# Two graph layers over a dense 8192 x 8192 adjacency on one core: strip ends, opening, transfers and last phase in another order

## The chip, the cores and the metric

One Trainium2 chip, one core. The time is the device time of one execution in microseconds (us), the median of the runs given.

## The reference

Two layers with a residual each, on 8192 nodes with 64 features. `adj` is dense float32 with about 17 non-zero entries in a row of 8192.

```python
# layer 0
h = relu(layernorm(x))
deg = sum(adj, axis=1);  neigh = adj @ h / (deg + 1)
x = x + concat([h, neigh], -1) @ W.T
# layer 1
h = relu(layernorm(x));  support = h @ weight
mask = adj != 0;  rank = cumsum(mask, axis=1);  deg = rank[:, -1:]
k = minimum(deg, 100);  pos = rank - (deg - k)
w = mask * where(pos > 0, 0.5 ** (k - pos), 0)
x = x + w @ support + bias
```

Layer 1 needs every node's output of layer 0, and both need `adj`, 256 MB of it. The weight `w` of an entry depends on how many non-zero entries follow it in its row, so it can be made as soon as the entry has been read.

## The kernel before, in words

**Tiling.** `adj` is read once, in 8 strips of 1024 destination nodes; a strip is 16 groups, a group is 4 tiles of 128 source nodes by 1024 destinations. A group is 2 MB of float32 and sits in one of four slots of `adj`. Rows and columns are reversed on the host, so that "how many follow" is "how many came before" in this order. Groups are numbered n = 0 to 127; strip s begins with n = 16 s.

**First phase, group n.** VectorE makes `mask` of the whole group (L850, ring of 3) and adds the group into `deg_acc` (L863); both run ahead of TensorE, the mask by two groups. TensorE does, in this order: `totals(n+1)`, 8 matmuls that count the non-zeros per tile (L374, into `tot`); then for each tile k: `rank(n,k,0)`, `l0(n,k)`, `rank(n,k,1)` (L387 into `rank_a`/`rank_b`; L409, adj @ h in float32, into `l`). ScalarE copies `tot` to `before` (L600), and two 4 KB transfers (L607, `put_before`) write these counts into row 0 of the mask, which `rank(n,0,0)` needs. ScalarE turns each rank into a code (L617, Relu to uint8), written to HBM at the end of the group ("stored" group, 0.5 MB), or into a bf16 weight (L614), which TensorE multiplies with `support` at once ("direct" group, L424). Only groups whose source nodes already have their `support` can be direct; `DIRECT_GROUPS` says how many groups at the end of each strip are. The first `PE_SUMS` groups get their row sums from TensorE (L405) instead of VectorE.

**Strip end.** After a strip's 16 groups its layer 0 is finished inside the next strip: `degree` (PE L471, DVE L890), `agg` (L483), then on VectorE `x1_sum` (sum and layernorm statistics) and `h1_part` (L915), then on TensorE `h1t` (transposes, L439), `support` (L446) and `own` (L500, L504). `ht` and `linear` need only `h` and run earlier. The tables `end_at` and `early_at`, one on each engine, say after which (group, tile) or group each part stands: engines run their own list in order, and semaphores connect the lists.

**Opening.** h = relu(layernorm(x)) is made in five pieces q of 8, 8, 16, 16, 16 tiles: `centre`, squares, `variance` on VectorE, `std` (Sqrt, L643) on ScalarE, then `root` (L779) and h on VectorE. `squares_at` and `x_std_at` place ScalarE's parts; a list at the end of VectorE's function places the pieces between the masks.

**Second phase.** For each stored group, last strip's part included, SP reads its 0.5 MB of codes back, VectorE and ScalarE decode 2560 and 1536 of 4096 columns (L994, L737) and TensorE does 8 matmuls with `support` (L567). The strip ends' last one (`end_late`) runs inside it. The codes use the four `adj` slots.

**Queues.** SP's queue: all loads of x, `adj` (each group as two halves, the first when `l0` has done half of the slot's old group), parameters, stores and reads of codes. ScalarE's queue: `put_before`. GpSimd's: output.

Of the kernel before, what the change touches and what calls it, by code (L numbers as in the profile page):

```python
# [31 lines left out]
P = 128  # L32
# [7 lines left out]
HALVES = 2  # L40
# [8 lines left out]
PE_SUMS = 5  # L49
SQUARES_FROM = 2  # L50
SUPPORTS_AT = 10
DVE_SHARE = 2560


DIRECT_GROUPS = (0, 2, 4, 6, 8, 10, 11, 12)


def build_program(nc, x_t, adj_t, rows_t, w_t, weight, bias, out_t):
# [36 lines left out]
    with ExitStack() as ctx:  # L95
# [30 lines left out]
        st = sb("st", [P, 11, 16], F32)  # L126
# [32 lines left out]
        code_in = [sem(f"code_in{g}") for g in range(SLOTS)]  # L159
# [9 lines left out]
        h_ready = sem("h_ready")  # L169
        squares_ready = sem("squares_ready")  # L170
# [49 lines left out]
        LN_STEPS = 9  # L220

        def temporaries(count):

            room = support[:].rearrange("p t f -> p (t f)").bitcast(F32)
            return [room[:, q * count * F:(q + 1) * count * F].rearrange("p (t f) -> p t f", f=F) for q in range(2)]


# [7 lines left out]
        def _(sp):  # L235
            half_cols = [slice(h * GROUP * STRIP // HALVES, (h + 1) * GROUP * STRIP // HALVES) for h in range(HALVES)]

            def load(n, half):
                sp.dma_start(adj[:, n % SLOTS, half_cols[half]], adj_groups[n][:, half_cols[half]]
                             ).then_inc(adj_in[n % SLOTS], 16)  # L240

            for q, (t0, t1) in enumerate(pieces):
                sp.dma_start(x_all[:, t0:t1, :], x_t[:, t0:t1, :]).then_inc(x_in[q], 16)
                if q < SLOTS:
                    for half in range(HALVES):
                        load(q, half)

            sp.wait_ge(consts, 1)
            for half in range(2):
                rows = halves[half]  # L250
                sp.dma_start(w1[rows, half, :], w_t[0:F, :]).then_inc(par_in, 16)
                sp.dma_start(w2[rows, half, :], w_t[F:2 * F, :]).then_inc(par_in, 16)
                sp.dma_start(wn[rows, half, :], weight).then_inc(par_in, 16)
                sp.dma_start(bias_col[rows, :], bias.unsqueeze(1)).then_inc(par_in, 16)

# [15 lines left out]
            for n in range(SLOTS, total):  # L271
                old = n - SLOTS
                sp.wait_ge(mask_ready, old + 1)
                if old >= PE_SUMS:
                    sp.wait_ge(deg_added, old + 1 - PE_SUMS)
                for half in range(HALVES):
# [4 lines left out]
                s = n // groups  # L281
                if s and n % groups == SUPPORTS_AT:
                    first_supports(s - 1)
                if n % groups == groups // 2:
# [4 lines left out]
            for n in range(total - SLOTS, total):  # L289
                if not is_direct(n):  # L290
                    store(n)
# [4 lines left out]
            for m, (s, g) in enumerate(code_groups):  # L296
                slot = m % SLOTS
                if m < SLOTS:
                    last = total - SLOTS + slot + 1
                    sp.wait_ge(mask_ready, last)  # L300
                    sp.wait_ge(deg_added, last - PE_SUMS)
                    sp.wait_ge(l0_done, HALVES * last)
                else:
                    sp.wait_ge(dec_dve, m - SLOTS + 1)
                    if m >= 2 * SLOTS:
                        sp.wait_ge(dec_act, m + 1 - 2 * SLOTS)
                sp.dma_start(adj[:, slot, 0:STRIP].bitcast(U8), codes[stored_before[s] + g]).then_inc(code_in[slot], 16)
                if m == groups - 1:
                    first_supports(strips - 1)

# [7 lines left out]
        def _(pool):  # L318
# [21 lines left out]
            link(nc.gpsimd.memset(here[:, 0:1], 0.0))  # L340

# [3 lines left out]
            link(nc.gpsimd.memset(ones[:], 1.0))  # L345
# [19 lines left out]
        def _(pe):  # L365
# [25 lines left out]
            def l0(n, k):  # L391
                s, g = divmod(n, groups)
                tau = g * GROUP + k
                if k % (GROUP // HALVES) == 0:
                    pe.wait_ge(adj_in[n % SLOTS], 16 * (HALVES * (n // SLOTS) + 1 + k // (GROUP // HALVES)))
# [15 lines left out]
                if k % (GROUP // HALVES) == GROUP // HALVES - 1:  # L411
# [24 lines left out]
            def transposes(nodes):  # L436

                for t in range(0, TILES, 2):
                    ins = nc.tensor.matmul(e0_ps[:, in_pair(t)], nodes[:, t:t + 2, :].rearrange("p t f -> p (t f)"), ident[:],  # L439
                                           start=True, stop=True)  # L440
# [54 lines left out]
            def end_own(e):  # L495
# [6 lines left out]
                for t in range(TILES // 2):  # L502
                    both = t_a[:, 2 * t:2 * t + 2, :].rearrange("p t f -> p (t f)")
                    ins = nc.tensor.matmul(e0_ps[:, in_half(t)], both, ident[:], start=e == 0, stop=True,  # L504
# [7 lines left out]
            totals(0)  # L512
            waiting = []
            for n in range(total):
                s, g = divmod(n, groups)
                if n + 1 < total:
                    totals(n + 1)
                for k in range(GROUP):
                    rank(n, k, 0)
                    l0(n, k)  # L520
                    rank(n, k, 1)
                    for t in waiting:
# [14 lines left out]
            end_late = {0: [end_agg], 7: [end_h1t], 9: [end_support, end_own]}  # L537
# [10 lines left out]
            end_degree(e_last)  # L548
            for m, (s, g) in enumerate(code_groups):
                slot = m % SLOTS  # L550
# [8 lines left out]
                pe.wait_ge(dec_dve, m + 1)  # L559
                if m >= SLOTS:  # L560
                    pe.wait_ge(dec_act, m + 1 - SLOTS)
                if s == 0 and g == TILES // GROUP - 1:
                    pe.wait_ge(lo_done, strips)
                w = adj[:, slot, 2 * STRIP:4 * STRIP].bitcast(BF16)
# [28 lines left out]
        def _(act):  # L593
# [8 lines left out]
            def put_before(n):  # L602

                act.wait_ge(before_ready, n + 1)
                for c in range(2):
                    row = F * c + n % groups * GROUP
                    act.dma_start(mask[0:1, n % RING, :, chunks[c]], before[row:row + GROUP, n % RING, :]  # L607
                                  ).then_inc(before_in[n % RING], 16)

            def relu(n, k, c):  # L610
                step = 2 * (GROUP * n + k) + c
                act.wait_ge(rank_done, step + 1)
                if is_direct(n):
                    nc.scalar.activation(w_direct[:, k % 2, chunks[c]].bitcast(I16), rank_ps[c][:], ACT.Relu, scale=CODE_UNIT  # L614
                                         ).then_inc(relu_done, 1)
# [12 lines left out]
            def neigh_copy(e):  # L628
                act.wait_ge(l0_done, HALVES * groups * (e + 1))
# [32 lines left out]
            def piece_squares(q):  # L662
                count = pieces[q][1] - pieces[q][0]
                centred, squares = temporaries(count)

                act.wait_ge(dve_step, q * LN_STEPS - (q - SQUARES_FROM) + 3)
                nc.scalar.activation(squares, centred, ACT.Square).then_inc(squares_ready, 1)

            def piece_std(q):
                std(q + 1, pieces[q][1] - pieces[q][0])  # L670

            end_at = {(0, 1): [partial_copy], (0, 2): [rank_v_copy], (2, 0): [x1_std], (3, 0): [h1t_copy],
# [364 lines left out]
```

## Time and profile before

| | |
|---|---|
| median of 3 runs (us) | 1237.28 (1235.81 to 1239.63) |
| the profiled execution: its own time, its span | 1239.74, 1237.9 |
| TensorE, VectorE, ScalarE busy | 93%, 85%, 64% |
| mean granted TensorE clock | 0.991 |
| moved | 355.75 MB, 287 GB/s |

Times within the trace count from the start of the span. A matmul's duration in the rows is pipelined with its neighbours; the step from one group's first matmul to the next one's is the pace.

### The profile page before, as it was taken

The page shows a single profiled execution, that of the slowest core. Times are in us where ns is not written, and L with a number is a line of the kernel's source. Part 1 is how long each engine was busy: PE and PEld are TensorE (multiplying, and loading weights), DVE is VectorE, ACT ScalarE, POOL GpSimd, SP SyncE. Part 2 cuts the span into 40 slices and gives each one's busy share as a digit, 9 for nine tenths or more (in the row PEclk, how much of TensorE's full clock was granted, in tenths as well). Part 3 has the DMA queues.
Part 4 walks back from the last instruction along what each step waited for, and adds up shares of the span by engine and source line. Part 5 has one row for each costly group of instructions (what it writes and reads, how often), then busy time and mean ns, then how long its engine had stood idle before and what let it go on. Part 6 is the DMA issues. An engine that isn't in the chain of part 4 may idle for free.

```text
span 1237.9 us, 18368 instructions
## 1 busy us (share of the span) xinstructions
PE 1149.6 (93%) x7252; PEld 488.2 (39%) x7252; DVE 1046.5 (85%) x569; ACT 792.6 (64%) x1312; POOL 15.4 (1%) x32
## 2 busy tenths in 40 slices
PE   1889998999899989999999999998999899989998
PEld 0333343334333433443344434443444344544443
DVE  3459979998989799979988888889888988788776
ACT  1456746776676657665766666666666666658774
POOL 2000000000000000000000000000000000000000
PEclk9999989999999999999999999999999999999999
DMA  8579978998899689968987888788877887258784
GB/s 342 171 249 341 398 253 307 364 386 288 302 370 380 235 285 371 352 236 289 342 312 252 292 305 279 249 284 291 291 263 238 312 277 247 103 194 320 261 301 164
DMA packets 64068, 355.75 MB, mean 287 GB/s; under 512 B 8752, under 2 KB 9776, under 8 KB 31216
## 3 DMA queue, kind: packets, MB, share of 16 engines
q1 hardware_dynamic: 61376, 351.69, 80.6%
q0 software_dynamic: 560, 1.84, 0.5%
q8 instruction: 58, 0.95, 0.3%
q10 hardware_dynamic: 2048, 1.05, 0.3%
q14 instruction: 26, 0.21, 0.0%
HBM read 312.05 MB, written 41.42 MB: 286 GB/s over the span
## 4 chain that ended last, share of the span: by engine, by line
PE 68%; DVE 12%; ACT 8%; DMA 5%; issue 5%; ACTq 2%; POOL 1%; DVEq 0%; POOLq 0%
PE l L409 23%; PE tot L374 8%; PE part L424 7%; PE rank_a L387 7%; PE rank_b L387 6%; DMA mask<-before 5%; ACT code L617 5%; PE part L567 4%; DVE deg_acc L863 3%; DVE mask L850 3%; PE rank_a L567 2%; PE rank_b L567 2%; ACTq L607 2%; PE e L439 1%; PE e L446 1%
## 5 line engine op out<-in xcount | busy, mean ns | idle before, releaser
L409 PE MATMUL l<-adj,h_all 128*64 128x512 f32 x2048 | 531.0, 598 | 0.0
L863 DVE TENSOR_TENSOR deg_acc<-deg_acc,adj 128x4096 f32<-128x4096 f32 x115 | 507.8, 4416 | 0.0
L850 DVE TENSOR_SCALAR mask<-adj 128x4096 bf16<-128x4096 f32 x128 | 293.2, 2291 | 76.3 <-PE rank_b L387 59.7
L617 ACT ACTIVATE code<-rank_b 128x512 uint8<-128x512 f32 x300 | 179.7, 599 | 129.4 <-PE rank_b L387 82.7
L387 PE MATMUL rank_a<-mask,here 128*64 128x512 bf16 x1024 | 202.0, 390 | 22.7 <-DMA mask<-before 9.5
L387 PE MATMUL rank_b<-mask,here 128*64 128x512 bf16 x1024 | 199.2, 384 | 7.6 <-ACT code L617 2.7
L617 ACT ACTIVATE code<-rank_a 128x512 uint8<-128x512 f32 x300 | 178.3, 594 | 39.7 <-PE rank_a L387 39.0
L614 ACT ACTIVATE w_direct<-rank_b 128x512 int16<-128x512 f32 x212 | 126.6, 597 | 90.7 <-PE rank_b L387 81.8
L409 PEld LDWEIGHTS l<-adj,h_all 128*64 128x64 f32 x2048 | 146.9, 138 | 81.6 <-issue 14.1
L374 PE MATMUL tot<-mask,later 128*64 128x512 bf16 x1024 | 136.3, 389 | 31.8 <-POOLq L352 20.6
L387 PEld LDWEIGHTS rank_b<-mask,here 128*64 128x64 bf16 x1024 | 58.9, 109 | 220.1 <-ACT code L617 112.2
L600 ACT ACTIVATE before<-tot 128x512 bf16<-128x512 f32 x128 | 76.4, 597 | 106.6 <-PE tot L374 106.0
L614 ACT ACTIVATE w_direct<-rank_a 128x512 int16<-128x512 f32 x212 | 126.2, 595 | 22.0 <-PE rank_a L387 11.1
L424 PE MATMUL part<-w_direct,support 128*64 128x512 bf16 x848 | 126.8, 379 | 0.0
L737 ACT ACTIVATE adj<-adj 128x1536 int16<-128x1536 uint8 x71 | 102.1, 1476 | 35.8 <-DMA adj<-codes 27.2
L994 DVE TENSOR_SCALAR adj<-adj 128x2560 int16<-128x2560 uint8 (+1 forms) x75 | 111.2, 1529 | 9.2 <-DMA adj<-codes 7.6
L387 PEld LDWEIGHTS rank_a<-mask,here 128*64 128x64 bf16 x1024 | 58.3, 109 | 143.2 <-ACT code L617 84.0
L374 PEld LDWEIGHTS tot<-mask,later 128*64 128x64 bf16 x1024 | 57.8, 112 | 90.4 <-POOLq L352 20.6
L424 PEld LDWEIGHTS part<-w_direct,support 128*64 128x64 f16 x848 | 48.2, 110 | 76.1 <-ACT w_direct L614 35.9
L567 PE MATMUL rank_a<-adj,support 128*128 128x512 bf16 x164 | 62.2, 379 | 4.9 <-DVE adj L994 4.9
L567 PE MATMUL rank_b<-adj,support 128*128 128x512 bf16 x164 | 62.2, 379 | 0.0
L567 PE MATMUL part<-adj,support 128*128 128x512 bf16 x272 | 60.6, 379 | 1.2 <-DVE adj L994 1.2
(109 smaller groups left out, 489.4 us busy)
## 6 DMA issues: line engine op xcount, KB each, us to landing
adj<-adj_t SPq DMA_DIRECT2D x256, 1024.0 KB, 6.2
codes<-code SPq DMA_DIRECT2D x75, 512.0 KB, 7.9
adj<-codes SPq DMA_DIRECT2D x75, 512.0 KB, 4.6
mask<-before ACTq DMA_DIRECT2D x256, 4.0 KB
adj_v<-rows_t SPq DMA_DIRECT2D x8, 256.0 KB, 8.1
x_all<-x_t SPq DMA_DIRECT2D x3, 512.0 KB, 17.8
out_t<-t_a POOLq DMA_DIRECT2D x4, 256.0 KB, 3.3
out_t<-t_c POOLq DMA_DIRECT2D x3, 256.0 KB, 3.3
```

The source lines that it names most:

```text
L374: ins = nc.tensor.matmul(tot_ps[halves[c], :], later[:, tiles - 1 - tau:2 * tiles - 1 - tau], mask[:, n % RING, k, chunks[c]], start=tau = ...
L387: ins = nc.tensor.matmul(rank_ps[c][rows, :], here[:, rows], mask[:, n % RING, k, chunks[c]], start=True, stop=True, skip_group_check=True)
L409: ins = nc.tensor.matmul(l0_ps[halves[c], :], h_all[:, place(tau), :], adj[:, n % SLOTS, cols], start=tau == 0, stop=True, skip_group_chec ...
L424: ins = nc.tensor.matmul(part_ps[rows, chunks[c]], support[:, place(tau), rows], w_direct[:, t % 2, chunks[c]], start=opening, stop=True, ...
L567: ins = nc.tensor.matmul(o_ps[s % 2][c], support[:, place(g * GROUP + k), :], w[:, k * STRIP + c * CHUNK:k * STRIP + (c + 1) * CHUNK], sta ...
L600: nc.scalar.activation(before[:, n % RING, :], tot_ps[:], ACT.Copy).then_inc(before_ready, 1)
L614: nc.scalar.activation(w_direct[:, k % 2, chunks[c]].bitcast(I16), rank_ps[c][:], ACT.Relu, scale=CODE_UNIT).then_inc(relu_done, 1)
L617: nc.scalar.activation(code[:, stored_index(n) % RING, k, chunks[c]], rank_ps[c][:], ACT.Relu).then_inc(relu_done, 1)
L737: nc.scalar.activation(adj[:, slot, 2 * STRIP:4 * STRIP].bitcast(I16)[:, cols], adj[:, slot, 0:STRIP].bitcast(U8)[:, cols], ACT.Copy, scal ...
L850: nc.vector.tensor_scalar(mask[:, n % RING].rearrange("p k i -> p (k i)"), adj[:, n % SLOTS, :], 0.0, None, ALU.not_equal).then_inc(mask_r ...
L863: nc.vector.tensor_tensor(deg_acc[:], deg_acc[:], adj[:, n % SLOTS, :], ALU.add).then_inc(deg_added, 1)
L994: nc.vector.tensor_scalar(adj[:, slot, 2 * STRIP:4 * STRIP].bitcast(I16)[:, cols], adj[:, slot, 0:STRIP].bitcast(U8)[:, cols], CODE_UNIT, ...
```

## The change

1. **Transfers.** A group is loaded by one 2 MB transfer instead of two of 1 MB, issued by ScalarE at the end of its group n (for group n+4); `put_before` moves from ScalarE's queue to SP's, in front of the store of the codes of the same group.
2. **Opening.** x comes in ahead of most of `adj`; GpSimd signals `here` and `later` (consts 1) before the other constants (consts 2); all squares are ScalarE's, those and the stds of pieces 0 to 2 stand ahead of its first rank; group 0 has two `l0` ahead of its first rank; `totals(n+1)` stands inside group n for n below 3; `PE_SUMS` 5 to 3. `piece_st` gives the pieces columns of their own.
3. **Strip ends.** `degree` within the strip itself (after (15, 2) on TensorE, last group on VectorE), `agg` after (0, 0) instead of (0, 2), x1_sum and h1_part one group earlier, `h1t` after (2, 0) instead of (2, 3), `support` and `own` after (2, 2) and (2, 3) instead of (3, 1); `ht`, `linear` 2 to 3 tiles earlier.
4. **Transposes** (`ht`, `h1t`, four each time) use TensorE's transpose instruction instead of a matmul with the identity.
5. **Second phase.** Nine code rooms instead of four, cut out of `code`, `deg_acc`, `adj` and `mask`; groups 4 and 5 are decoded whole by ScalarE, 0 to 3, 6 and 7 whole by VectorE; the last strip's `h1t` stands after product 4 instead of 7, `support` and `own` after 6 instead of 9. `DIRECT_GROUPS` has 12 instead of 11 for strip 6, so 74 groups are stored instead of 75.

All masks are VectorE's, as before.

```diff
-PE_SUMS = 5
+PE_SUMS = 3
+CODE_SLOTS = 9
+DVE_DECODES = (0, 1, 2, 3, 6, 7)
+ACT_DECODES = (4, 5)
-DIRECT_GROUPS = (0, 2, 4, 6, 8, 10, 11, 12)
+DIRECT_GROUPS = (0, 2, 4, 6, 8, 10, 12, 12)
 # SP
+            load_x(0); load_x(1); load_x(2); load(0); load_x(3); load(1); load_x(4); load(2); load(3)
+            sp.wait_ge(consts, 2)
...
-            for n in range(SLOTS, total):
-                old = n - SLOTS
-                sp.wait_ge(mask_ready, old + 1)
-                ...
-                for half in range(HALVES):
-                    sp.wait_ge(l0_done, HALVES * old + half + 1)
-                    load(n, half)
-                if not is_direct(old):
-                    store(old)
+            put_before(0)
+            for n in range(total):
+                if n + 1 < total:
+                    put_before(n + 1)
...
+                if not is_direct(n):
+                    store(n)
 # TensorE
-                    ins = nc.tensor.matmul(e0_ps[:, in_pair(t)], nodes[:, t:t + 2, :]..., ident[:], start=True, stop=True)
+                    ins = nc.tensor.transpose(e0_ps[:, in_pair(t)], nodes[:, t:t + 2, :]..., ident[:])
-            end_at = {(0, 0): [end_degree], (0, 2): [end_agg], (2, 3): [end_h1t], (3, 1): [end_support, end_own]}
-            early_at = {(13, 0): [end_ht], (14, 0): [end_linear]}
+            end_at = {(0, 0): [end_agg], (2, 0): [end_h1t], (2, 2): [end_support], (2, 3): [end_own]}
+            early_at = {(12, 1): [end_ht], (13, 1): [end_linear], (15, 2): [end_degree]}
-            end_late = {0: [end_agg], 7: [end_h1t], 9: [end_support, end_own]}
+            end_late = {4: [end_h1t], 6: [end_support, end_own]}      # end_agg ahead of product 0
 # ScalarE
+            def load(n):
+                old = n - SLOTS
+                act.wait_ge(mask_ready, old + 1)
+                if old >= PE_SUMS:
+                    act.wait_ge(deg_added, old + 1 - PE_SUMS)
+                act.wait_ge(l0_done, old + 1)
+                act.dma_start(adj[:, n % SLOTS, :], adj_groups[n]).then_inc(adj_in[n % SLOTS], 16)
...
+                if n + SLOTS < total:
+                    load(n + SLOTS)          # last in group n
-            end_late = {6: [x1_std], 9: [h1t_copy], 11: [support_hi], 13: [support_lo, own_copy]}
+            end_late = {4: [x1_std], 5: [h1t_copy], 8: [support_hi], 9: [support_lo, own_copy]}
 # VectorE
-            end_at = {0: degree, 1: x1_sum, 2: h1_part}
...
+                if s and g == 0:
+                    x1_sum(s - 1)
+                if s and g == 1:
+                    h1_part(s - 1)
+                if g == groups - 1:
+                    first_rows(s)
+                    degree(s)
                 row_sums(n + 1)
-            end_late = {1: degree, 3: x1_sum, 7: h1_part, 12: residue}
+            end_late = {3: x1_sum, 6: h1_part, 8: residue}
```

## Rows read from the trace of the kernel before

**Rows 1.** The page: busy us and shares of the engines.

```profile
PE 1149.6 (93%) x7252; PEld 488.2 (39%) x7252; DVE 1046.5 (85%) x569; ACT 792.6 (64%) x1312; POOL 15.4 (1%) x32
```

**Rows 2.** Windows: us, busy (x) of PE, PEld, DVE, ACT, POOL; clock, DMA share, GB/s.

```profile
0.00:168.30 168.30, 129.78 (x744) 51.24 (x744) 116.72 (x91) 86.04 (x157) 7.59 (x25) 0.99 0.85 306
168.30:1069.50 901.20, 861.48 (x5750) 367.06 (x5752) 803.67 (x372) 591.17 (x1059) 0.00 (x0) 0.99 0.84 293
1069.50:1237.90 168.40, 158.30 (x760) 69.88 (x756) 126.08 (x108) 115.42 (x97) 7.86 (x7) 1.00 0.69 241
```

**Rows 3.** Timeline of a stored group of strip 1 (start, duration, what).

```profile
259.58 1.03 PE L374 MATMUL tot<-mask,later 128*64 128x512 bf16 x8
...
260.42 0.33 SPq L260 DMA_DIRECT2D codes<-code  x1
...
261.28 1.19 ACTq L607 DMA_DIRECT2D mask<-before  x2
...
266.26 1.03 PE L374 MATMUL tot<-mask,later 128*64 128x512 bf16 x8
```

**Rows 4.** Chain that ended last, in the same group (start, duration, what).

```profile
261.89 5.58 DMA mask<-before
```

**Rows 5.** Windows: stored groups of strip 1, direct groups of strip 5.

```profile
225.00:260.00 35.00, 32.65 (x206) 11.62 (x202) 32.67 (x10) 25.23 (x46) 0.00 (x0) 1.00 1.00 380
740.00:780.00 40.00, 39.92 (x290) 17.18 (x288) 34.56 (x12) 26.34 (x47) 0.00 (x0) 1.00 0.84 288
```

**Rows 6.** DMA issues in 225:260 (count, KB each, median us to landing).

```profile
codes<-code SPq DMA_DIRECT2D x5, 512.0 KB, 8.5
```

**Rows 7.** Timeline of a direct group, strip 6.

```profile
888.58 1.03 PE L374 MATMUL tot<-mask,later 128*64 128x512 bf16 x8
...
896.33 1.03 PE L374 MATMUL tot<-mask,later 128*64 128x512 bf16 x8
```

**Rows 8.** Groups of instructions by line (count, busy us, mean ns, idle before).

```profile
L863 DVE TENSOR_TENSOR deg_acc<-deg_acc,adj 128x4096 f32<-128x4096 f32 x115 | 507.8, 4416 | 0.0
L850 DVE TENSOR_SCALAR mask<-adj 128x4096 bf16<-128x4096 f32 x128 | 293.2, 2291 | 76.3 <-PE rank_b L387 59.7 <-DMA adj<-adj_t 16.4
...
L737 ACT ACTIVATE adj<-adj 128x1536 int16<-128x1536 uint8 x71 | 102.1, 1476 | 35.8 <-DMA adj<-codes 27.2 <-PE rank_b L567 4.9 <-PE part L567 3.5
```

**Rows 9.** Timeline of the end of strip 1, inside strip 2.

```profile
299.69 1.95 PE L471 MATMUL e<-ones,deg_part 128*128 128x1 f32 x16
...
322.62 1.16 PE L439 MATMUL e<-ident,t_c 128*128 128x128 f32 x8 [2.34 <-DVE t_c L915]
```

**Rows 10.** Timeline of the opening.

```profile
20.65 1.92 PE L374 MATMUL tot<-mask,later 128*64 128x512 bf16 x8 [20.65 <-POOLq L352]
...
23.23 1.89 ACTq L607 DMA_DIRECT2D mask<-before  x2
...
29.68 0.64 PE L387 MATMUL rank_a<-mask,here 128*64 128x512 bf16 x2 [4.41 <-DMA mask<-before]
...
37.56 0.20 DVE L779 RECIPROCAL st<-st 128x8 f32<-128x8 f32 x1 [16.19 <-ACT st L643]
...
39.01 2.29 DVE L850 TENSOR_SCALAR mask<-adj 128x4096 bf16<-128x4096 f32 x1
```

**Rows 11.** Timeline where the second phase begins.

```profile
1080.04 0.17 DVE L890 TENSOR_SCALAR st<-e 128x8 f32<-128x8 f32 x1 [7.83 <-PE e L471]
...
1080.36 4.44 DVE L994 TENSOR_SCALAR adj<-adj 128x4096 int16<-128x4096 uint8 x2
1084.71 0.68 DVE L902 TENSOR_TENSOR t_a<-e,st 128x512 f32<-128x512 f32 x1
```

**Rows 12.** Chain: totals at the start of groups 1, 2 and 7.

```profile
41.35 1.05 PE tot L374 x8
...
54.29 1.05 PE tot L374 x8
...
104.41 0.88 PE tot L374 x8
```

More of the change, by code:

```diff
@@ L39 @@
 RING = 3
-HALVES = 2
 MAX_NEIGH = 100
@@ L158, in build_program @@
         code_out = [sem(f"code_out{g}") for g in range(RING)]
-        code_in = [sem(f"code_in{g}") for g in range(SLOTS)]
+        code_in = [sem(f"code_in{g}") for g in range(CODE_SLOTS)]
         support_v_in = sem("support_v_in")
@@ L254, in _, with put_before @@
                 sp.dma_start(bias_col[rows, :], bias.unsqueeze(1)).then_inc(par_in, 16)
+            def put_before(n):
+                sp.wait_ge(before_ready, n + 1)
+                for c in range(2):
+                    row = F * c + n % groups * GROUP
+                    sp.dma_start(mask[0:1, n % RING, :, chunks[c]], before[row:row + GROUP, n % RING, :]
+                                 ).then_inc(before_in[n % RING], 16)
             def store(n):
@@ L296, in _ @@
             for m, (s, g) in enumerate(code_groups):
[L297 to L308, printed above, removed]
+                slot = m % CODE_SLOTS
+                if m == 1:
+                    sp.wait_ge(deg_ready, strips)
+                elif 2 <= m < 7:
+                    last = total - SLOTS + (0, 1, 2, 2, 3)[m - 2]
+                    sp.wait_ge(mask_ready, last + 1)
+                    sp.wait_ge(deg_added, last + 1 - PE_SUMS)
+                    sp.wait_ge(l0_done, last + 1)
+                elif 7 <= m < CODE_SLOTS:
+                    sp.wait_ge(rank_done, 2 * tiles * strips)
+                elif m >= CODE_SLOTS:
+                    old = m - CODE_SLOTS
+                    if by_dve[old]:
+                        sp.wait_ge(dec_dve, decoded(by_dve, old))
+                    if by_act[old]:
+                        sp.wait_ge(dec_act, decoded(by_act, old))
+                if m == groups - 2:
                     first_supports(strips - 1)
+                sp.dma_start(code_rooms[slot][0], codes[stored_before[s] + g]).then_inc(code_in[slot], 16)
             last = strips - 1
@@ L600, in fetch_before, with load @@
                 nc.scalar.activation(before[:, n % RING, :], tot_ps[:], ACT.Copy).then_inc(before_ready, 1)
[L602 to L608, printed above, removed]
+            def load(n):
+                old = n - SLOTS
[4 more added lines that the diff above has]
+                act.dma_start(adj[:, n % SLOTS, :], adj_groups[n]).then_inc(adj_in[n % SLOTS], 16)
             def relu(n, k, c):
@@ L697, in _ @@
                     relu(n, k, 0)
-                    if k == 0 and n + 1 < total:
-                        put_before(n + 1)
                     relu(n, k, 1)
+                    if (k, 1) == fetch_at:
+                        fetch_before(n + 1)
                     if s == 0 and (n, k) in squares_at:
```

365 lines of the change are left out of this document (193 added, 172 removed).

## The prediction

> **What bounds the kernel now.** I read the page first [rows 1]: TensorE 93% busy, VectorE 85%. That is a mean over stages with different limits, so the windows come next [rows 2]: an opening strip of 168.3 us, strips 1 to 7 up to the last group, 901.2, and the last group with the second phase, 168.4. What sets the pace is seen inside a group. Call T the start of a group's `totals`.
>
> A *direct* group takes 896.33 - 888.58 = 7.75 us [rows 7], and TensorE is busy in 39.92 of 40 us there [rows 5]: TensorE's pace. A *stored* group takes 266.26 - 259.58 = 6.68 [rows 3]. It lacks the 16 products of a direct one; 8 matmuls of that size take some 0.86 (1.03 less the pipelined tail), so TensorE alone would need 7.75 - 1.72 = 6.0. Three others stand just above that: VectorE's mask and row sum, 2.29 + 4.42 = 6.71 [rows 8]; the DMA engines, share 1.00 at 380 GB/s [rows 5], 6.9 us for 2.62 MB; and the two small transfers `put_before`. The second of them was issued at about 261.9 and landed 5.58 later [rows 4], at T + 7.9, while the rank that needs it could start at T + 6.7 + 0.9 = T + 7.6. ScalarE spends 1.19 us on the issues too [rows 3]. So a stored group can't become much faster than 6.7, whatever is taken off one of the four. Room is elsewhere: in the opening and at the strip ends.
>
> *Strip ends.* Strips 1 to 7 hold 59 stored groups and 52 direct ones before the last group: 59 x 6.68 + 52 x 7.75 = 797. The other 104 us are ends, 14.9 a strip. TensorE's work in one is the degrees' 1.95, five sets of 1.1 (`ht`, `linear`, `agg`, `h1t`, `support`), `own` and merge 2.1: some 9.5. So 5.4 a strip is waiting, of which 2.3 show as `h1t` waiting for VectorE's L915 [rows 9].
>
> *Opening.* TensorE waits 20.65 us for GpSimd's constants, then until 29.68 for the first small transfers [rows 10]. VectorE stands 16.19 us before L779, because ScalarE's `std` of piece 1 stands behind its first ranks; so mask 2 starts at 39.01. Group 1 starts at 41.35, group 2 at 54.29, group 7 at 104.41 [rows 12]: some 10.5 a group between the last two.
>
> **The change, part by part.**
>
> *Opening.* With the stds of pieces 0 to 2 ahead of the ranks VectorE never stands there; masks 0 to 2 follow their loads. The first rank, though, needs `put_before(0)`, now on SP's queue behind 10.5 MB of loads and eight parameter loads: today's, on its own queue, came only at 29.68, about when those loads are through. I take 31.5 (30 to 33). From there: rank of group 1 at 42 (low clock as today); groups 1 and 2 hold 6.0 - 0.9 + 3.4 (row sums by TensorE) and their `totals` stand after tile 2, so the next put is issued some 8.9 after the rank and lands after 10.8. T of group 3 is then 62.7. Groups 3 to 6 at the stored pace P below, 7.1: group 7 at 91 instead of 104.4. Up to group 16: 5 P, two groups of 7.6 with `ht` and `linear`, one P, and one of 9.9 with the degrees: 158.8 against 168.3. **-9.5.**
>
> *Transfers.* ScalarE issues the 2 MB load at about T + 0.2, under its last Relu; it is queued behind nothing that is late, since VectorE's row sum of that group is a whole group old except at strip ends. SP issues the store of codes at T + 0.84, as now [rows 3], and `put_before(n+1)` after `before` is copied, at T + 1.8 and T + 2.4. What is new is what is in flight in front of the puts. Today the put has a queue of its own and still took 5.58: it waited for the large ones issued ahead of it on the other queue. Now a whole load and a store, 2.62 MB, have just been issued. A store issued at T + 0.84 lands 8.5 later in such a stage [rows 6]; a put right behind it lands at D = 9.4. By bytes: 6.9 for 2.62 MB, 1.6 (8.5 less 6.9) for issue and landing, from T + 0.2: D = 8.7. I take 9.0; from 7.9 (as now) to 9.4. The put is for the *next* group's rank, and a group's `totals` start when the group before ends, so two groups take 5.2 (a stored group without `totals`) + D: P = 7.1, against 6.68; ends of the range 6.68 (DMA, VectorE) and 7.3. In direct groups there is no store: 2.1 MB at 288/0.84 = 343 GB/s is 6.1, D = 0.2 + 6.1 + 1.6 = 7.9, needed at 8.6: no cost, 0.7 to spare. For strips 1 to 7, 58 stored groups x 0.42 = 24, less some 6 where an end's work fills the wait: **+18.**
>
> *Strip ends.* The degrees move into group 15; VectorE waits for them there (some 3.5 us, cover: its masks are two groups ahead) and starts `x1_sum` one group earlier. Following VectorE's list from the strip's first T: mask to 3.1, `x1_sum` (8 operations, 5.5) from 3.8 when `agg` is through, row sum 4.4, next mask 2.3, done at 15.9; TensorE wants that mask at 14.6. It waits 1.3 instead of 5.4 a strip; `h1t`, `support` and `own` then find their inputs. ScalarE's load of that point waits for the row sum done at 13.6, its Relus behind it, and is not late. 7 x 4.1 = 28.7, less 1 for one more direct group (7.75 for 6.68): **-27.5** (-14 to -32).
>
> *Transposes.* 16 sets of four, 1.16 a set [rows 9], each matmul in two passes. If the own form takes one pass, 0.58 is saved a set, 9 in all; if as many, nothing. Part of it lies in waits: **-4** (0 to -9).
>
> TensorE's sets take 1.16, 290 ns a transpose [rows 9]. The Trainium skill, "TensorE: Matmul & The Clock Gate", Part 4, gives about 275 ns for a bf16 transpose in its own form within a kernel; by that this term would be nearly 0, and the total 4 higher.
>
> *Second phase.* TensorE is busy in 158.3 of 168.4 [rows 2]; its only long wait there is for decode 4, behind `x1_sum`. After: VectorE has the degrees before group 127's end, then decodes 0 to 3 (2.25 each [rows 11]), x1_sum until 22 us after that group's first rank, decode 6, `h1_part` until 26. TensorE is through product 4 at 20 and waits for `h1t`, which now stands there, until 26: 5.8 of waiting instead of 3.9, and decode 5, on ScalarE (3.9 for 4096 columns by 1476 ns for 1536 [rows 8]) behind its `std`, just fits. The start costs 3.5 more. The nine rooms save nothing visible, since VectorE is held at each strip's change by the sums of the one before, not by transfers. One group fewer: -1.7. **+2** (-2 to +6).
>
> **Sum.** -9.5 + 18 - 27.5 - 4 + 2 = -21 against a span of 1237.9: 1217; its own time is 1.8 above the span and the median 2.5 below its own time, so **1216**.
>
> **Rivals.**
>
> *A, the sum above:* the put waits behind load and store, D = 9.0. For it: [rows 4], a put alone on its queue that waited 5.58.
>
> *B, the put slips in.* If a put on SP's queue goes ahead once the load is half through, D is under 8.2 and P stays 6.68, at the limit of DMA and VectorE. Then +18 and 6 of the opening go: 1216 - 24 = **1192**. Against it: today's puts, behind two loads of 1 MB, did not.
>
> The Trainium skill, "DMA: Bandwidth & Descriptors", Queues, rings and completion order, says that each DMA engine alternates between the rings of the queues a packet at a time, of some 9 to 17 descriptors; whether a 2 MB load is one packet an engine or two decides between A and B, and no row shows it.
>
> *C, slower: the put lands later still.* If load and store are served one after the other at the rate of the direct groups, 6.1 + 1.4, and a following load gets in ahead, D = 10.3, P = 7.75. That is 0.65 x 70 stored groups, x 0.85, = +39, and the direct groups lose their margin, some +5: **1260**. It decides from P = 7.5 (D = 9.7), where the gains are used up. Against it: DMA engines at 1.00 and 380 GB/s do both kinds at once.
>
> *D, nothing.* The ends' wait comes back as VectorE's degree wait (3.5 us a strip, if masks have no lead), and P = 7.1: 1216 + 24 = **1240**.
>
> **Chances.** A 0.43, B 0.27, C 0.17, D 0.13. The predicted time is A's, 1216. Range: B's 1192 is near the low end, C's price mostly above the high end, so 1190 to 1249. 0.3%, 3.7 us, is about what three runs can tell. Faster by more: A (0.41, its own range is 1200 to 1234) and B, 0.68; within: 0.12; slower: 0.20.
>
> **What would show it.** Steps of `totals`: 7.1 in stored groups of strips 1 to 3 with TensorE's rank waiting for DMA mask<-before there (B: 6.7 and no wait; C: over 7.5), 7.75 in direct ones; DMA share in those groups near 0.93 instead of 1.00. Group 7 at about 91, group 16 at 159. The wait of `h1t` gone, one of `totals` for a mask some 1.3 long in group 2 of a strip. Transposes: half the instructions on L439. Second phase: a wait of 5 to 6 us after product 4. Wrong if the small transfers land as early as now, if ScalarE's Relus stand behind its load's wait for the row sum, or if the first rank comes after 35.

## The result and the profile after

| | before | after |
|---|---|---|
| median (us) | 1238.32 (1235.81 to 1239.63, 4 runs) | 1267.27 (1263.36 to 1268.01, 4 runs) |
| profiled execution: its own time, its span | 1239.74, 1237.9 | 1266.6, 1264.9 |
| mean granted TensorE clock | 0.991 | 0.976 |

The ratio is 1.023 (95% interval 1.0202 to 1.0258): 29 us slower, where 1216 was predicted. The page of the changed kernel:

```profile
PE 1138.5 (90%) x7164; PEld 477.1 (38%) x7164; DVE 1049.7 (83%) x566; ACT 801.6 (63%) x1312; POOL 15.9 (1%) x32
...
PEclk9899989899999999999999999999999999989999
...
PE 68%; DMA 21%; ACT 4%; SPq 2%; DVE 2%; issue 2%; POOL 1%; DVEq 0%; POOLq 0%
...
L894 DVE TENSOR_SCALAR mask<-adj 128x4096 bf16<-128x4096 f32 x128 | 293.2, 2291 | 109.1 <-DMA adj<-adj_t 81.2
L425 PE MATMUL rank_a<-mask,here 128*64 128x512 bf16 x1024 | 205.9, 398 | 92.3 <-DMA mask<-before 79.3
```

TensorE has less to do than before and all the same ends later. A fifth of the chain that ended last is now DMA, and TensorE's first rank of a group waits 79.3 us for `put_before` (9.5 before). The same three windows as [rows 2]:

```profile
0.00:170.20 170.20, 126.16 (x742) 52.23 (x744) 126.84 (x95) 88.81 (x158) 8.01 (x25) 0.95 0.80 296
170.20:1094.90 924.70, 854.30 (x5688) 355.94 (x5686) 798.81 (x367) 600.59 (x1062) 0.00 (x0) 0.98 0.76 286
1094.90:1264.90 170.00, 158.05 (x742) 68.90 (x738) 124.01 (x105) 112.24 (x93) 7.86 (x7) 0.98 0.64 236
```

The opening strip takes 170.2 instead of 168.3 (158.8 predicted), strips 1 to 7 924.7 instead of 901.2 (about 889 predicted), the rest 170.0 instead of 168.4 (+2 predicted). The clock is lower than in [rows 2] everywhere. Stored groups of strip 1 in the changed kernel's timeline (start, duration, what, idle before it), beside [rows 3]:

```profile
213.73 0.64 PE L425 MATMUL rank_a<-mask,here 128*64 128x512 bf16 x2 [2.31 <-DMA mask<-before]
214.16 1.92 PE L447 MATMUL l<-adj,h_all 128*64 128x512 f32 x4
...
219.58 1.02 PE L447 MATMUL l<-adj,h_all 128*64 128x512 f32 x4
...
220.66 1.03 PE L412 MATMUL tot<-mask,later 128*64 128x512 bf16 x8
...
220.95 0.33 ACTq L659 DMA_DIRECT2D adj<-adj_t  x1
221.49 0.33 SPq L298 DMA_DIRECT2D codes<-code  x1
...
222.35 1.19 SPq L291 DMA_DIRECT2D mask<-before  x2
...
226.84 1.03 PE L412 MATMUL tot<-mask,later 128*64 128x512 bf16 x8
...
230.20 0.41 PE L425 MATMUL rank_a<-mask,here 128*64 128x512 bf16 x2 [2.33 <-DMA mask<-before]
```

The group that starts at 220.66 is short, 6.18: its put had gone out early in the long group before it (10.27, from 210.39) and was there. The next, from 226.84, waits 2.33 us for the put issued at 222.35, which by the chain landed at 230.15, 9.5 after the T of 220.66:

```profile
222.97 7.18 DMA mask<-before
```

The set of l matmuls behind the first wait, at 214.16, takes 1.92 us instead of 1.02. That is the clock; windows of the same stretch (the last three columns are granted clock, DMA share, GB/s):

```profile
213.70:217.00 3.30, 3.27 (x12) 1.29 (x14) 2.64 (x2) 1.05 (x2) 0.00 (x0) 0.50 0.94 398
217.00:230.20 13.20, 10.87 (x71) 3.70 (x67) 11.30 (x4) 8.93 (x17) 0.00 (x0) 1.00 0.81 303
```

After an idle stretch of 2.31 us TensorE runs for 3.3 us at the lower of its two levels, 1.2 GHz, and loses 1.7 us. Ten such stretches at the lower clock begin in strips 1 to 7. Nine stand behind one of the 14 waits of over 2 us for a put there; the other five of these waits, of 2.27 to 2.41 us, have none behind them, and the tenth stretch stands behind a wait of 1.41 that came 2.5 us after one of 0.85 for a mask:

```profile
263.32 0.41 PE L425 MATMUL rank_a<-mask,here 128*64 128x512 bf16 x2 [2.41 <-DMA mask<-before]
...
719.83 1.05 PE L412 MATMUL tot<-mask,later 128*64 128x512 bf16 x8 [0.85 <-DVE mask L894]
722.29 0.64 PE L425 MATMUL rank_a<-mask,here 128*64 128x512 bf16 x2 [1.41 <-DMA mask<-before]
```

```profile
263.40:266.70 3.30, 3.30 (x22) 1.15 (x22) 3.30 (x2) 2.25 (x5) 0.00 (x0) 1.00 1.01 424
722.30:725.60 3.30, 3.30 (x11) 1.25 (x12) 3.30 (x2) 1.09 (x2) 0.00 (x0) 0.50 1.03 441
```

So a pair of stored groups takes 14.8, or 16.5 with a drop of the clock. Strip 1's groups 4 to 11 (counted from 0) average 8.05, from 204.21 to 268.59; 7.1 was predicted. The kernel before has 7.04 there, from 209.95 to 266.26, not the 6.68 of the one group of [rows 3].

### The profile page after: what moved, and what is told of

The parts are those of the page before. It is cut to its first block, busy times and chain, and to the rows that moved or that the text cites. A ratio compares the mean times of both kernels' runs of the same rounds, so it can differ in the third digit from the quotient of the medians.

```text
span 1264.9 us, 18037 instructions
## 1 busy us (share of the span) xinstructions
PE 1138.5 (90%) x7164; PEld 477.1 (38%) x7164; DVE 1049.7 (83%) x566; ACT 801.6 (63%) x1312; POOL 15.9 (1%) x32
## 4 chain that ended last, share of the span: by engine, by line
PE 68%; DMA 21%; ACT 4%; SPq 2%; DVE 2%; issue 2%; POOL 1%; DVEq 0%; POOLq 0%
PE l L447 25%; DMA mask<-before 21%; PE rank_a L425 8%; PE part L462 7%; PE tot L412 6%; PE rank_b L425 6%; PE part L617 4%; PE rank_a L617 2%; PE rank_b L617 2%; ACT before L650 2%; SPq L291 2%; PE e L483 1%; ACT code L667 1%; PE e L508 1%; DVE adj L1037 1%
## 5 line engine op out<-in xcount | busy, mean ns | idle before, releaser
L447 PE MATMUL l<-adj,h_all 128*64 128x512 f32 x2048 | 540.1, 607 | 0.0
L908 DVE TENSOR_TENSOR deg_acc<-deg_acc,adj 128x4096 f32<-128x4096 f32 x117 | 517.0, 4418 | 0.0
L425 PE MATMUL rank_a<-mask,here 128*64 128x512 bf16 x1024 | 205.9, 398 | 92.3 <-DMA mask<-before 79.3
L667 ACT ACTIVATE code<-rank_b 128x512 uint8<-128x512 f32 x296 | 177.1, 598 | 102.7 <-PE rank_b L425 101.3
L412 PE MATMUL tot<-mask,later 128*64 128x512 bf16 x1024 | 134.2, 384 | 22.1 <-POOLq L379 15.2
L650 ACT ACTIVATE before<-tot 128x512 bf16<-128x512 f32 x128 | 76.4, 597 | 70.0 <-PE tot L412 69.6
L412 PEld LDWEIGHTS tot<-mask,later 128*64 128x64 bf16 x1024 | 58.3, 111 | 82.9 <-POOLq L379 15.2
L1037 DVE TENSOR_SCALAR adj<-adj 128x2560 int16<-128x2560 uint8 (+1 forms) x38 | 56.7, 1546 | 0.9 <-DMA adj<-codes 0.9
L796 ACT ACTIVATE adj<-adj 128x1536 int16<-128x1536 uint8 (+1 forms) x37 | 56.3, 1588 | 0.7 <-DMA adj<-codes 0.7
L617 PE MATMUL rank_a<-adj,support 128*128 128x512 bf16 x104 | 40.7, 391 | 0.7 <-DVE adj L1037 0.7
L617 PE MATMUL rank_b<-adj,support 128*128 128x512 bf16 x104 | 40.4, 389 | 0.0
L617 PE MATMUL part<-adj,support 128*128 128x512 bf16 x112 | 25.2, 379 | 0.4 <-DVE adj L1037 0.4
```

The lines of the kernel that those rows point to most:

```text
L412: ins = nc.tensor.matmul(tot_ps[halves[c], :], later[:, tiles - 1 - tau:2 * tiles - 1 - tau], mask[:, n % RING, k, chunks[c]], start=tau = ...
L425: ins = nc.tensor.matmul(rank_ps[c][rows, :], here[:, rows], mask[:, n % RING, k, chunks[c]], start=True, stop=True, skip_group_check=True)
L447: ins = nc.tensor.matmul(l0_ps[halves[c], :], h_all[:, place(tau), :], adj[:, n % SLOTS, cols], start=tau == 0, stop=True, skip_group_chec ...
L617: ins = nc.tensor.matmul(o_ps[s % 2][c], support[:, place(g * GROUP + k), :], w[:, k * STRIP + c * CHUNK:k * STRIP + (c + 1) * CHUNK], sta ...
L650: nc.scalar.activation(before[:, n % RING, :], tot_ps[:], ACT.Copy).then_inc(before_ready, 1)
L667: nc.scalar.activation(code[:, stored_index(n) % RING, k, chunks[c]], rank_ps[c][:], ACT.Relu).then_inc(relu_done, 1)
```

## The experiments

Each ran beside the kernel before on the same chip; the ratio is to that, with its 95% interval. D is the time from a group's `totals` to the landing of the put issued in it. The last two columns are of the profiled execution: TensorE's wait for the puts in the whole span, and the mean granted clock. The waits include the one for the first put of all, 9.7 in the changed kernel, 10.5 in e9 and 4.3 in e3.

| kernel | median (us) | ratio | waits for puts | clock |
|---|---|---|---|---|
| changed | 1267.27 | 1.023 (1.0202 to 1.0258) | 79.3 | 0.976 |
| e1, store behind the put | 1221.89 | 0.9844 (0.9796 to 0.9892) | 44.4 | 0.990 |
| e2, load in halves | 1226.62 | 0.9855 (0.9797 to 0.9914) | 37.9 | 0.980 |
| e9, e1 and e2 | 1202.31 | 0.9689 (0.9654 to 0.9723) | 22.2 | 0.988 |
| e11, queues back, loads whole | 1235.16 | 0.9953 (0.9928 to 0.9977) | 40.5 | 0.989 |
| e3, queues back, loads halved | 1202.09 | 0.9678 (0.9638 to 0.9718) | 11.5 | 0.993 |
| e4, before + transfers part | 1276.69 | 1.0277 (1.0235 to 1.0318) | 76.4 | 0.982 |
| e5, filler | 1255.57 | 1.0115 (1.0081 to 1.015) | 67.4 | 0.982 |
| e6, e3 with old strip ends | 1220.23 | 0.9827 (0.9788 to 0.9865) | 14.0 | 0.984 |
| e7, e3 with old transposes | 1211.55 | 0.9755 (0.9722 to 0.9787) | 12.9 | 0.991 |
| e8, e3 with h1t one product later | 1201.58 | 0.9682 (0.964 to 0.9723) | 16.8 | 0.991 |
| e12, e3 with two more shifts | 1204.47 | 0.9701 (0.967 to 0.9732) | 8.8 | 0.989 |

**e1: the store behind the put.** SP's loop, changed kernel:

```diff
                 if n + 1 < total:
                     put_before(n + 1)
+                if n and not is_direct(n - 1):
+                    store(n - 1)
...
-                if not is_direct(n):
-                    store(n)
```

> The changed kernel with one edit on SP's list: the 0.5 MB store of a group's codes is issued behind the next group's two small transfers instead of ahead of them. Theory Q (a small transfer waits until what was issued ahead of it, on either queue, has moved): only the load is then ahead, D = 0.2 + 1.3 + 6.1 + 0.6 = 8.2 after the group's start, stored pace (5.2 + 8.2)/2 = 6.7 to 6.9 instead of 7.4 and more, waits of TensorE for mask<-before gone nearly, and with them the drops of the granted clock: 70 stored groups x 0.6 and about ten drops at 1.7, 1267 to about 1210. Theory L (loads come late since a whole one is issued at the end of a group, VectorE waits 81 us for adj): nothing changes, 1262 to 1270.

45 to 48 us come back by the order of two issues on one queue. In strip 1 the `totals` stand at 208.58 and 214.92, the chain gives the put between them

```profile
210.90 6.70 DMA mask<-before
```

which is D = 17.60 - 8.58 = 9.0, and the pace of strip 1's groups 4 to 11 is 7.02. The prediction's own formula, (5.2 + D) / 2, gives 7.1 for 9.0. The put waits for what was issued ahead of it; late loads as the cause of this part are out, since their issue was not touched. The expectation had the direction right and the size too large: D of 8.2 and 1210 were expected, 9.0 and 1222 came, and 44.4 us of waits remain.

**e2: the load in halves.** Changed kernel; `l0_done` counts half groups:

```diff
-                act.wait_ge(l0_done, old + 1)
-                act.dma_start(adj[:, n % SLOTS, :], adj_groups[n]).then_inc(adj_in[n % SLOTS], 16)
+                act.wait_ge(l0_done, 2 * old + h + 1)
+                act.dma_start(adj[:, n % SLOTS, HALF[h]], adj_groups[n][:, HALF[h]]).then_inc(adj_in[n % SLOTS], 16)
...
                     relu(n, k, 1)
+                    if k == 1 and n + SLOTS < total:
+                        load(n + SLOTS, 0)
```

> The changed kernel with its loads in two halves of 1 MB again, the first issued by ScalarE after tile 1 of the group, the second at its end; SP's order unchanged (store ahead of the small transfers). Q: ahead of a small transfer stand half a load and the store, 3.05 + 1.3, about as in the kernel before: D about 7.9, stored pace 6.7, 1200 to 1215. L: the loads start half a group earlier, so about the same result, but by VectorE's waits for adj falling from 81 us to under 20; if only size matters and not lateness, see the wait of mask<-before.

As much as e1, by another step: half of each load goes out before the put is issued. It does a second thing: the same bytes move in twice as many packets of half the size, as the queue of the loads shows on the two pages, changed kernel first:

```profile
q10 hardware_dynamic: 17856, 260.05, 55.6%
q10 hardware_dynamic: 35712, 260.06, 61.7%
```

Whether the earlier half or the smaller packets bring the put forward was not tested; no run issues both halves at the end of the group. The time is above the 1200 to 1215 expected. Most stored groups of strips 1 to 3 take 6.2 to 7.5, but one in each of strips 1, 3 and 5 takes 11.3 to 12.9, with a wait of 3.4 to 3.9 us for a put and the clock low behind it; why those puts come so late stays open.

**e3: the queues back.** Changed kernel; SP issues loads (halves) and stores, ScalarE the puts, behind the first Relu of a group from group 3 on:

```diff
                     relu(n, k, 0)
+                    if k == 0 and n >= PE_SUMS and n + 1 < total:
+                        put_before(n + 1)
                     relu(n, k, 1)
```

> The changed kernel with the transfers part undone: loads in halves by SP as in the kernel before, small transfers by ScalarE, store behind the loads. Opening, strip ends, transposes and second phase stay changed. If the transfers part alone makes the loss, stored pace returns to 6.7 and the total is what the other parts give: opening -9, ends -27, transposes -4 to -9, second phase +2: about 1200. If the other parts lose too, it stays above 1230.

1202, 3.2% faster than before. Its three stretches, for [rows 2]:

```profile
0.00:156.80 156.80, 128.07 (x742) 52.23 (x744) 126.92 (x95) 88.22 (x158) 9.15 (x25) 0.97 0.88 328
156.80:1032.90 876.10, 848.83 (x5696) 352.73 (x5694) 796.74 (x367) 593.12 (x1063) 0.00 (x0) 1.00 0.86 301
1032.90:1201.60 168.70, 156.75 (x734) 68.31 (x728) 124.09 (x105) 111.41 (x91) 7.85 (x7) 0.98 0.64 234
```

-11.5, -25.1 and +0.3 against before. So the rest of the change does about what was said of it, and the transfers part takes all of it and 29 us more. Against e3 the changed kernel loses 13.4 in the opening strip, 48.6 in strips 1 to 7 and 1.3 in the last stretch.

**e4: the transfers part alone, on the kernel before.** The same lines, the other way round.

> The kernel before with the transfers part of the change alone (whole loads by ScalarE at the end of a group, small transfers by SP ahead of the same group's store). Q: stored groups go from 6.7 to 7.4 and more in pairs of a short and a long one, with drops of the clock: +50 to +70, 1285 to 1305. If the transfers part is harmless and the loss lies elsewhere: 1235 to 1245.

TensorE's waits for puts rise as in the full change (76.4 against 79.3), but the cost is 34 us (0.0277 x 1242), not the 68 (1.023 - 0.968 = 0.055) that e3 shows in the company of the other parts. It is also less than the 50 to 70 that was expected. Some 12 of the 34 between the two figures is clock: by the granted clocks of all runs, e4 adds 19 us at half clock to the kernel before and the changed kernel 44 to e3, and each microsecond at half clock costs half of one. For the rest, the kernel before has other waits that such a delay can fill, as the 2.34 in [rows 9]; that this accounts for it was not shown.

**e9 and e11: which of the steps.** e9 is e1 and e2 together. e11 is e3 with each load whole, issued when the group's last product is through.

> The changed kernel with both single steps together: SP issues the store of codes behind the put, and ScalarE's load goes out in two halves, the first after tile 1 of the group. Puts stay on SP's queue, the loads on ScalarE's. Alone the first gave 0.984 of the kernel before and the second 0.986; all queues back gave 0.968. If the put waits only for what was issued ahead of it (a store of 0.5 MB, and a load of 2 MB where half of it could already be through), the two add up and it comes to within 5 us of the queues put back: 1202 to 1208, 0.970, waits for the put under 25 us, stored groups at 6.8. If ScalarE's issues are themselves a cost (its first half waits for TensorE's product with the next Relus behind it, and single groups of 11 to 13 us showed in the run with the halves alone), it stays at 0.980 or above.

> The changed kernel with the queues put back (puts by ScalarE, loads and stores by SP; 0.968), but each load whole, 2 MB in one transfer issued when the group's last product is through, as in the changed kernel, instead of two halves. It tells which of the two it is. If the queue and the order of issue are what cost the 65 us, whole loads cost little here: the put goes out at T + 0.9 to T + 2, about as the load does, D near 8, pace under 6.9, 1202 to 1212, 0.968 to 0.976. If what costs is 2 MB in one piece (a put behind it in the DMA engines must wait for all of it, on whichever queue it stands), the put lands at T + 9 again: 1235 to 1265, over 0.995.

e9 is as fast as e3 without any queue put back, so with the order and the halves right the queues no longer matter to the total. In strip 1 of e9 a group takes 6.18, and the next rank waits 0.59; timeline, then chain:

```profile
200.33 1.03 PE L414 MATMUL tot<-mask,later 128*64 128x512 bf16 x8
...
206.51 1.03 PE L414 MATMUL tot<-mask,later 128*64 128x512 bf16 x8
...
208.13 0.41 PE L427 MATMUL rank_a<-mask,here 128*64 128x512 bf16 x2 [0.59 <-DMA mask<-before]
```

```profile
202.64 5.45 DMA mask<-before
```

D = 208.09 - 200.33 = 7.8. The forecast of waits under 25 us held, that of steps of 6.8 was too high: they are 6.2 to 7.5 in strips 1 to 3, 6.33 on average in strip 1's groups 4 to 11, where e3 has 6.87. e9 gives this back in the opening, which ends at 160.4 (156.8 in e3), and at the strip ends, where TensorE waits up to 1.0 us a strip for a copy of ScalarE's (e3 has no such wait). e11 lies between its two forecasts (1235, at the lower end of "whole loads cost"): with a whole 2 MB load and a store ahead of it the put lands at D of 8.2 and 8.6 in strip 1, up to 10.6 in strips 2 and 3, even on a queue of its own, and TensorE waits 40.5 us in 40 groups; VectorE's masks also wait 53.5 us for whole loads (8.8 in e3). Halving is worth 0.9953 - 0.9678, 34 us. Putting the queues back with the loads whole is worth 1.023 - 0.9953, again 34: the puts then no longer stand on one queue with the store, and come to less than e1 gets from the order alone (48).

**e5: filler for the clock.** Changed kernel; 14 small matmuls ahead of the first rank of stored groups 4 to 11:

```diff
+                if 4 <= g < 12 and not is_direct(n):
+                    filler(n)
                 for k in range(GROUP):
                     rank(n, k, 0)
...
+            def filler(n):
+                for rows in halves * 7:
+                    nc.tensor.matmul(e1_ps[rows, 0:2 * tiles - 1], here[:, rows], later[:], start=True, stop=True, skip_group_check=True)
```

> The changed kernel, with 14 small matmuls of known constants (127 columns each, some 0.9 us together, into a bank that is idle there) ahead of the first rank of each stored group 4 to 11 of a strip: more work, and nothing else moved. It is for the granted clock alone. The put binds the pairs of groups (T to landing 9.5), so 0.9 us more of TensorE's work falls into its wait and moves no start. Theory K (the clock's drops are a cost of their own): the waits of 2.3 us, after which the clock stands at half for 3.4 us, become waits of some 1.4 or less, the drops in these groups go, half-clock time falls from 63 us to under 45, and the kernel is 8 to 15 us faster than the changed one: 1254 +- 5, 1.010 of the kernel before. Theory W (only the waiting costs, the clock follows anyway): 0.9 us in 35 groups comes on top where the wait was short, half-clock time stays near 63, 1267 to 1290.

More work, and faster: 1255.57, a ratio lower by 0.0115, 14 us, with both intervals some 4 us wide to either side. ("Half-clock time" is 2 x (1 - mean clock) x span: 61 for the changed kernel, 45 here.) The waits in a pair of groups are now these:

```profile
228.97 0.41 PE L425 MATMUL rank_a<-mask,here 128*64 128x512 bf16 x2 [1.81 <-DMA mask<-before]
...
244.18 0.41 PE L425 MATMUL rank_a<-mask,here 128*64 128x512 bf16 x2 [1.75 <-DMA mask<-before]
```

and the window over them has the full clock:

```profile
218.00:244.20 26.20, 22.56 (x194) 9.38 (x190) 23.43 (x8) 17.43 (x31) 0.00 (x0) 1.00 0.91 344
```

Pairs take 15.1 to 15.2 where the changed kernel has 14.8 or 16.5. So the clock's drops are a cost of their own. Their size: in the two profiled executions 16 us less at half the clock are worth 8, and the spans differ by 6.9. But the profiled execution of e5, 1259.71, lies 4 above its median. Over all runs the granted clock is 0.982 to 0.989 in e5 (median 0.9855, 36 us at half clock) and 0.976 to 0.978 in the changed kernel (61): 25 us less, worth 12, where the medians say 14.

**e6 and e7: the size of two parts.** e3 with the strip ends of strips 0 to 6 in the old order (and 11 direct groups in strip 6, because the twelfth would read a support not yet made), and e3 with `nc.tensor.matmul(..., ident[:], start=True, stop=True)` for `nc.tensor.transpose`.

> The changed kernel with its queues put back (1202, 0.968 of the kernel before), and the strip ends of strips 0 to 6 in the order of before: degrees, agg, h1t, support and own on TensorE, ScalarE and VectorE at their old places, and one direct group fewer in strip 6, because its first direct product would read a support that the old order has not made by then. What the new order is worth is the difference. By the prediction: +27.5, 1229, 0.990. By the traces since: steps of groups 0 to 5 of a strip sum to 50.0 with the new order and 52.3 with the old, since VectorE's mask of group 4 still comes late behind x1_sum and h1_part (12.8 us after the one before it): 7 x 2.3 less 1 = +15, 1217, 0.980.

> The changed kernel with its queues put back (0.968), and the 16 sets of four transposes as matmuls against the unit matrix again (two passes each, 1.16 us a set instead of 0.66). As predicted, part of it in waits: +4, 0.971. All of it on the path: 16 x 0.5 = +8, 0.974. All of it hidden: 0.968.

Ends: 0.0149, 18 us (the two intervals leave some 7 to either side), where 27.5 was predicted. TensorE's waits in strips 1 to 7 of e6 and of e3 (us in total, times, longest):

```profile
PE e L478 <- DVE t_c L964: 16.1, 7, 2.3
PE rank_a L426 <- ACT code L671: 8.3, 13, 1.2
```

```profile
PE rank_a L426 <- ACT code L667: 9.8, 13, 0.8
PE tot L413 <- DVE mask L896: 4.1, 7, 1.4
```

The 2.3 a strip of h1t go and 0.6 for a mask come: 12 us. The rest can be clock. Behind four of e6's seven waits for h1t TensorE runs for over 3 us at half clock, as here:

```profile
560.54 0.66 PE L478 MATMUL e<-ident,t_c 128*128 128x128 f32 x4 [2.34 <-DVE t_c L964]
```

```profile
561.40:564.60 3.20, 3.20 (x14) 1.19 (x12) 3.20 (x1) 1.08 (x2) 0.00 (x0) 0.50 0.98 316
```

The granted clocks are 0.984 to 0.988 in e6's runs and 0.991 to 0.994 in e3's: some 20 us more at half clock, worth 10. So this wait, too, was in part paid twice.

Transposes: 0.0077, 9.5 us (some 6 to either side), by all 16 sets; in e3's list of lines a transpose is 305 and 287 ns, 32 of each, in e7 there are twice as many of the same length:

```profile
L478 PE MATMUL e<-ident,t_c 128*128 128x128 f32 x32 | 5.7, 305 | 5.4 <-DVE t_c L960 5.4
L478 PE MATMUL e<-ident,h_all 128*128 128x128 f32 x32 | 5.3, 287 | 0.0
```

```profile
L478 PE MATMUL e<-ident,t_c 128*128 128x128 f32 x64 | 10.2, 307 | 5.4 <-DVE t_c L960 5.4
L478 PE MATMUL e<-ident,h_all 128*128 128x128 f32 x64 | 9.3, 288 | 0.0
```

So the own form takes one pass where the matmul takes two. The 8.5 us less of busy time are within the interval of the 9.5 measured: nearly all of it seems to lie on the path.

**e8 and e12: tries at a faster kernel.** e8: `end_late = {5: [end_h1t], 7: [end_support, end_own]}`, ScalarE's std behind decode 5. e12: h1t at 8, support and own at 10, and VectorE's mask of group 3 ahead of the row sum of group 1.

> The changed kernel with its queues put back (0.968), and in the second phase TensorE's h1t behind product 5 instead of 4, support and own behind product 7 instead of 6, and ScalarE's std and h1t copy behind its decode 5 instead of std ahead of it. If TensorE's wait after product 4 (step of 8.15 us where others take 2 to 5) is for h1t and for a decode 5 queued behind std: -4 to -6, 1197, 0.964. If the decodes bind anyway (VectorE and ScalarE have the same eight to make before x1_sum's support is wanted) the wait moves one product on and nothing is won: 0.968.

> A try at a faster kernel, on the one with its queues put back (0.968, TensorE 94% busy): VectorE makes the mask of group 3 of a strip ahead of the row sum of group 1 instead of behind it (TensorE waited 3.6 us in all for masks at the strips' changes), and in the second phase h1t stands behind product 8, support and own behind product 10, as late as before the change (moving them by one product only moved the wait of 5.4 us on, to 3.6 and 5.5). Expected: -3 from the masks and -3 to -6 from the second phase, 1195, 0.963. If TensorE is the bound at these places too, or VectorE's decodes are: 0.968.

Neither is faster than e3. In e8 the wait for h1t falls from 5.4 to 3.6, TensorE's other waits there stay as in e3, and the 1.8 us do not show in the median; in e12 it is gone, and waits of 7.5 us for VectorE's decodes (L1041, 4 times) stand in its place. None of e3, e8, e9 and e12 can be told from the others: 1202, 3% under before, is where these parts lead.

## Why the prediction was wrong

**Transfers: +24 predicted (18 in strips 1 to 7, 6 within the opening's sum), +68 measured (after against e3), and nearly the whole error.** The mechanism was A's: a small transfer waits for what was issued ahead of it (e1, e2 and e9 move only that). Rival B, the put that slips in, and D, nothing gained, did not happen. The step that failed is "A put right behind it lands at D = 9.4 ... I take 9.0 ... P = 7.1". Two things were wrong with it.

First the size: D was 9.5 in the group shown, a little over the upper end I gave, and 9.4 to 9.9 in all but one of the waiting groups of strips 1 to 3 (10.3 in that one). The better estimate stood beside it, the store's 8.5 from [rows 6]; the estimate by bytes, 8.7, drew it down to 9.0. By the same formula 9.5 gives 7.35 for a group, 0.25 x 70 = 17 us more.

Second a missing term: I priced a wait as its length. With D = 9.5 it came to 2.3 us in every second group, and TensorE's clock halved for 3.3 us after nine of the 14 longest; the mean step in strip 1 became 8.05 (rival C's P was 7.75 and its 1260 the nearest to the time, but from a D of 10.3 and with no term for the clock). In the profiled execution the clock was low for 61 us against 22 before (2 x (1 - 0.991) x 1237.9), worth at most 20. The page had a row for the clock, and the sum had no term for it.

In strips 1 to 7 the two close the account: 58 groups at 7.35 instead of 6.68, less the 6 that an end fills, are 33, and ten drops of 1.7 are 17; 50 together, where the changed kernel loses 48.6 to e3. The fit is rough, since e3's own groups are a little slower than 6.68. With the first miss alone the time would have come to some 1233, still faster than before; the clock and the opening turned the sign.

The opening bore it too: first rank at 31.36 (31.5 predicted), group 7 at 94.5 (91), group 16 at 170.2 (158.8), with a put wait of 2.60 at 159.15. With the queues back group 16 starts at 156.8: 13.4 lost there, where 6 was priced.

**"A stored group can't become much faster than 6.7"** was wrong: e9 has groups of 6.18, the changed kernel's own short groups too, and e9's average of 6.33 in strip 1 is below three of the four bounds named. Over these eight groups the DMA engines move 395 GB/s, so 380 was not their limit, and VectorE is never idle:

```profile
194.20:244.80 50.60, 49.85 (x324) 17.66 (x322) 50.59 (x17) 39.73 (x72) 0.00 (x0) 1.00 1.00 395
```

Eight times VectorE's 6.71 are 53.7, 3.1 more than they took: its lead of two masks bridged that, and over a longer run of stored groups 6.7 would be the bound again, by this working.

**Direct groups, no cost:** right from a strip's group 6 on, 7.75 as in [rows 7] in strips 6 and 7. Group 5 of both, itself direct, takes 9.3 with a put wait of 1.4.

**Strip ends: -27.5, measured -18.** The 5.4 a strip were what remained of 14.9 after an estimate of TensorE's work, not a wait that a row showed; 2.3 was. Part of that remainder was no end at all: 59 stored groups were priced at 6.68, the pace of one, where strip 1's groups 4 to 11 average 7.04; if the others are alike, 21 of the 104 us were theirs. The wait of `totals` for a mask was 0.86 at 452.10 in the changed kernel (1.3 predicted).

**Transposes: -4, measured -9.5.** One pass instead of two was right, its half in waits was too much. The duration of 275 ns that the prediction set beside 290 ns did not speak against the gain: an instruction lasts 287 to 305 ns here in either form, but they overlap, and a set of four takes 0.66 us (the row at 560.54 above) instead of 1.16.

**Second phase: +2, measured +1.6.** The wait after product 4 is 5.4 (5.8 predicted).

The terms other than the transfers, at a pace of 6.7, were predicted to give about -45 (-15.5 opening, -27.5, -4, +2) and gave -40 (e3 against before, 0.0322 x 1242): each off, the errors partly cancelling. That the sum of these came out near is luck in part.

## What to carry to other kernels

A 4 KB transfer that the next step needs must be issued ahead of the megabytes, whichever queue they are on: here, the large one cut in two and the store put behind, no queue had to be swapped. A wait of TensorE that comes back in every group can be paid twice, as a wait and as the half clock after it, so price it with both. And when a change has five parts, a bad one hides four good ones; undo one at a time from the whole.

## What the runs showed of the hardware

- A put of 4 KB was 7.18 us under way behind a 2 MB load and a 0.5 MB store issued just ahead, 6.70 where only the load was (the store of a group earlier), 5.45 behind a load of which half had gone earlier, in packets of half the size. A queue of its own shielded it only in part (5.87 in e11, with a whole load and a store just ahead on the other queue; up to 8.0 in a group of strip 3 where D is 10.6):

```profile
201.81 5.87 DMA mask<-before
```

- Idle stretches of 2.31 and 2.33 us on TensorE were followed by 3.3 us at the lower clock; 1.75 and 1.81 in e5 and 1.69 in e1 were not. The length of one wait does not decide: 2.41 at 263.32 was not followed by it, and 1.41 at 722.29 was, 2.5 us after one of 0.85.
- The Trainium skill, "DMA: Bandwidth & Descriptors", Queues, rings and completion order, has the rings of the queues served in turn by the packet. The runs agree only so far: with the same load and store just ahead, a put on a ring of its own was faster (5.87 in e11 against 7.18 in the changed kernel), but far from free of the large transfers.
